# A pair's tail and third softmax layer moved from the attention lane to the head of the last layer's lane

### Which function is being tuned?

```
# L0: 32 query heads, 8 key heads of 8, additive mask
attn = softmax(q @ k.T / sqrt(8) + mask);  x = layernorm(attn @ v @ Wo + bo + x) * gamma + beta
# L1: 16 heads of 8 along 256 columns: softmax, then mean and std of v under it
mean = attn @ v;  std = sqrt(relu(attn @ v**2 - mean**2))
x = (masked_instance_norm(x) * std + mean) * mask
# L2: 16 heads of 16 over layernorm(ctx)
x = x + tanh(gate) * (softmax(q @ k.T * 16**-0.5) @ v @ Wo.T)
# L3: RWKV layer: token shift, five mixes, scan over 128 tokens per head, group norm, gate, then a channel mix
s = a + w_t * s;  out_t = r_t @ (u * a + s);  x = x + (groupnorm(out) * g) @ Wo.T
x = x + sigmoid(xr @ Wr.T) * (relu(xk @ Wk.T)**2 @ Wv.T)
```

### What was edited?

What stood in `attention` behind layer 1 becomes a generator of its own, `tail`: the sqrt of the variances, the turned mean and std, x2, the normed context, all of layer 2, and x3. In each round `tail(j - 1)` followed by `layer3(j - 1)` is threaded with `attention(j)`, which now ends with layer 1. The tail uses banks 4 to 7 only, its turned queries and keys lie in a part of A3, and its exps take one bank each. The turned x, ctx and mask come from DRAM, written there by the host ahead of the launch, and so do the columns for the first rows of the last layer. The copies X3L and STC go away. The first layer's products use banks 4 and 5; `turn_maxima(1)` waits for x3 of the pair before, as it did.

```diff
-        def turns(eng, order, attention, layer3):
+        def turns(eng, order, attention, tail, layer3):
+            def behind(j):
+                yield from tail(j, j == 0)
+                yield from layer3(j, False)
             for _ in attention(0, True):
                 pass
             for j in range(1, NPAIR):
-                a, b = attention(j, False), layer3(j - 1, False)
+                a, b = attention(j, False), behind(j - 1)
                 for step in order:
                     next(a if step == "A" else b)
-            for _ in layer3(NPAIR - 1, False):
+            for _ in behind(NPAIR - 1):
                 pass
...
+                sp.dma_start(CXT[:, :, :, :], tv[j]).then_inc(sem["cxt_in"], 16)
+                sp.dma_start(M0T[:, :, :], mtv[j]).then_inc(sem["m0t_in"], 16)
+            def first_rows(j):
+                for c in BOTH:
+                    sp.dma_start(STC3[:, c, :, :], tv[j, :, c, 0:NC, 0:2]).then_inc(sem["rows_in"], 16)
...
# TensorE, head of attention
-                for c in BOTH:
-                    turn_two(c, C[:, c, :])
-                    turn_two(c, X[:, c, :], D).then_inc(seq[c]["xc_t"], 1)
-                    yield
-                for c in BOTH:
-                    last = pe.transpose(PB[:, 3, D + P * c:D + P * c + P], M0[:, c, :], ID[:, :])
...
# TensorE, in the new tail
+                if not first:
+                    pe.wait_ge(sem["tr3"], at(j - 1, "tr3"))
+                    pe.wait_ge(sem["l3_done"], at(j - 1, "l3_done"))
                 for c in BOTH:
                     pe.wait_ge(seq[c]["c_hat"], at(j, "c_hat"))
-                    turn_two(2 + c, CH[:, c, :]).then_inc(seq[c]["c_t"], 1)
+                    turn_two(6 + c, CH[:, c, :]).then_inc(seq[c]["tail_pe"], 1)
...
+                for m in range(4):
+                    c, tg, bank = m // 2, m % 2, 4 + 2 * (m % 2)
...
+                def scores(u):
+                    for k in range(4):
+                        last = mm(PB[:, 6 + r, P * k:P * k + P], KT2[rows_, c, 4 * tg + k, :], QT2[rows_, c, 4 * tg + k, :], start=True, stop=True)
+                scores(0)
+                scores(1)
+                for u in range(8):
+                    if u < 6:
+                        scores(u + 2)
+                    products(u)
+                    yield
...
# ScalarE, in the new tail
-                for m in range(4):
-                    exp_pair(AT2 + m)
+                for u in range(8):
+                    act.wait_ge(sem["scores2"], at(j, "scores2", SCORES2["exp"] + u + 1))
+                    act.activation(PROB[:, u, :], PB[:, 6 + u % 2, :], ACT.Exp).then_inc(sem["exp_done2"], 1)
...
# VectorE, layer3
-                dve.tensor_copy(X3L[:, :, :], X3[:, :, :]).then_inc(sem["dve3"], 1)
-                dve.tensor_copy(STC3[:, :, :, :], STC[:, :, :, :]).then_inc(sem["x3_free"], 1)
```

More of the change, by code:

```diff
@@ L80 @@
 )
+TAIL_PE = {n: k + 1 for k, n in enumerate(("c_t", "ms_t", "x2_t", "proj2", "qn2_t", "kn2_t", "o_back2", "o_t2", "res2"))}
+TAIL_ACT = {"std1": 1, "ct2_sb": 3, "x2_sb": 4, "hi2": 7, "kt2_sb": 8, "o_raw2": 9, "ot2_sb": 10}
+MAX_READ2 = {"split": 5, "nm2": 6}
+SCORES2 = {"m_t2": 5, "exp": 5}
+EXP_DONE2 = {"exp": 2}
 PROJ3 = {n: k + 1 for k, n in enumerate(("wd3", "w3", "k3", "vt3", "v3", "r3", "g3"))}
@@ L204, in build @@
         ATR = T5
+        QT2, KT2 = (A3[:, 2 * n:2 * n + 2].rearrange("p d c b t -> p (d c b t)").bitcast(F16)
+                    .rearrange("p (c k t) -> p c k t", c=2, k=8) for n in range(2))
         GB = RUK[:, :, :, :].rearrange("p c b t -> p (c b t)")
@@ L274, in _ @@
             xv, cv, mv, ov = pair(x), pair(ctx_in), pair(mask0), pair(out)
+            tv, mtv = turned.rearrange("(j c) p n t -> j p c n t", c=2), pair(mask0_t)
             mxv = mask1.rearrange("(j c) o d -> j o (c d)", c=2)
@@ L367, in turn_packed, with packed @@
                 return last
-            def attention(j, first):
-                def packed(n, lo, qn, kn):
-                    for c in BOTH:
-                        pe.wait_ge(seq[c][lo], at(j, lo))
-                        turn_packed(2 + c, qn(c)).then_inc(seq[c]["packed_t"], 1)
-                        yield
-                        turn_packed(c, kn(c)).then_inc(seq[c]["packed_t"], 1)
-                        if c == 0:
-                            yield
+            def packed(j, lo, done, bank, qn, kn):
+                for c in BOTH:
+                    pe.wait_ge(seq[c][lo], at(j, lo))
+                    turn_packed(bank + 2 + c, qn(c)).then_inc(seq[c][done], 1)
+                    yield
+                    turn_packed(bank + c, kn(c)).then_inc(seq[c][done], 1)
+                    if c == 0:
+                        yield
+            def attention(j, first):
                 def maxima(base, n_pairs, unit_pair):
-                    layer = {AT0: 1, AT1: 2, AT2: 3}[base]
+                    layer = {AT0: 1, AT1: 2}[base]
                     for c in BOTH:
@@ L406, in attend @@
                     issued = 0
-                    layer = {AT0: 0, AT1: 1, AT2: 2}[base]
+                    layer = {AT0: 0, AT1: 1}[base]
                     pe.wait_ge(sem["m_sb"], at(j, "m_sb", 2 * layer + 1))
@@ L435, in turn_back, with out_turn, out_project @@
                     last.then_inc(seq[c]["o_back"], 1)
[L437 to L448, removed]
-                for c in BOTH:
-                    turn_two(c, C[:, c, :])
-                    turn_two(c, X[:, c, :], D).then_inc(seq[c]["xc_t"], 1)
-                    yield
-                pe.wait_ge(sem["m0_in"], at(j, "m0_in"))
-                for c in BOTH:
-                    last = pe.transpose(PB[:, 3, D + P * c:D + P * c + P], M0[:, c, :], ID[:, :])
[L456 to L461, removed]
+                def out_turn(c):
+                    pe.wait_ge(seq[c]["o_norm"], at(j, "o_norm", 1))
+                    turn_two(2 + c, ON[:, c, :]).then_inc(seq[c]["o_t"], 1)
+                def out_project(c):
+                    pe.wait_ge(seq[c]["ot_sb"], at(j, "ot_sb"))
+                    project(PB[:, 2 + c, D:2 * D], [OT[:, c, n, :] for n in range(NC)],
+                            [wcol("o0", n) for n in range(NC)], row("bo0")).then_inc(seq[c]["res"], 1)
+                pe.wait_ge(sem["cxt_in"], at(j, "cxt_in"))
+                for c in BOTH:
                     project(PB[:, 2 + c, 0:D], [CXT[:, c, 2 + n, :] for n in range(NC)], [wcol("q0", n) for n in range(NC)], row("bq0"))
@@ L504, in attention @@
                 if not first:
-                    for c in BOTH:
+                    for c in (1, 0):
                         pe.wait_ge(seq[c]["x3"], at(j - 1, "x3"))
@@ L589, in attention, with tail @@
                 yield
+            def tail(j, first):
+                yield
+                if not first:
+                    pe.wait_ge(sem["tr3"], at(j - 1, "tr3"))
+                    pe.wait_ge(sem["l3_done"], at(j - 1, "l3_done"))
                 for c in BOTH:
                     pe.wait_ge(seq[c]["c_hat"], at(j, "c_hat"))
-                    turn_two(2 + c, CH[:, c, :]).then_inc(seq[c]["c_t"], 1)
+                    turn_two(6 + c, CH[:, c, :]).then_inc(seq[c]["tail_pe"], 1)
+                yield
+                pe.wait_ge(seq[1]["o_norm"], at(j, "o_norm"))
@@ L593, in attention @@
                 for c in BOTH:
-                    yield
[L595 to L600, removed]
+                    pe.wait_ge(seq[c]["tail_act"], at(j, "tail_act", TAIL_ACT["std1"]))
@@ L601, in attention @@
+                    for a in range(2):
+                        pe.transpose(PB[:, 4 + c, P * a:P * a + P], MEAN[:, c, a, :], ID[:, :])
+                        last = pe.transpose(PB[:, 4 + c, D + P * a:D + P * a + P], STD[:, c, a, :], ID[:, :])
+                    last.then_inc(seq[c]["tail_pe"], 1)
+                    yield
                 for c in BOTH:
-                    pe.wait_ge(seq[c]["ct2_sb"], at(j, "ct2_sb"))
+                    pe.wait_ge(seq[c]["tail_act"], at(j, "tail_act", TAIL_ACT["ct2_sb"]))
@@ L610, in attention @@
+                    yield
                 for c in BOTH:
[L611 to L617, removed]
+                    pe.wait_ge(seq[c]["tail_act"], at(j, "tail_act", TAIL_ACT["x2_sb"]))
@@ L618, in attention @@
+                    project(PB[:, 6 + c, 0:D], [X2T[:, c, n, :] for n in range(NC)],
+                            [wcol("q2", n) for n in range(NC)]).then_inc(seq[c]["tail_pe"], 1)
+                    yield
+                yield from packed(j, "lo2", "tail_pe", 4, lambda c: QN2[:, c, :, :].rearrange("p a b -> p (a b)"), lambda c: KN2[:, c, :, :].rearrange("p a b -> p (a b)"))
                 yield
                 K2 = 3 * HD2 + 1
-                def l2_scores(bank, c, tg, keys_out):
+                for c in BOTH:
+                    pe.wait_ge(seq[c]["qt2_sb"], at(j, "qt2_sb"))
+                    pe.wait_ge(seq[c]["tail_act"], at(j, "tail_act", TAIL_ACT["kt2_sb"]))
@@ L629, in l2_scores @@
```

(153 more changed lines are left out.)

208 lines of the change are left out of this document (80 added, 128 removed).

### Where does the old version spend its time?

One profiled execution on the slowest core, in us unless ns is written; L12 is line 12 of the kernel. 1 busy time (PEld: TensorE's weight loads), 2 busy tenths in 40 slices (PEclk: granted clock), 3 DMA queues, 4 the chain that ended last, 5 costly groups with the idle time before them and its releaser, 6 DMA issues. The chain is left out here.

```text
span 1423.1 us, 20449 instructions
## 1 busy us (share of the span) xinstructions
PE 1043.4 (73%) x8419; PEld 614.7 (43%) x8419; DVE 864.7 (61%) x1576; ACT 715.5 (50%) x1002; POOL 221.0 (16%) x316
## 2 busy tenths in 40 slices
PE   3566688587876788677886788767885878867774
PEld 2232454255442554335542554335542455424433
DVE  5373367844785458854677547854678447765353
ACT  2626465364735556175654557265563557445211
POOL 0020013101230012200240012300132002400120
PEclk9567889697786879789795978878796888969676
DMA  5000000000000000000000000000000000000000
GB/s 181 5 10 8 1 5 3 16 1 8 5 10 9 1 9 5 10 9 8 5 10 9 1 8 5 10 9 0 12 1 18 1 9 2 1 0 1 8 0 7
DMA packets 16883, 14.99 MB, mean 11 GB/s; under 512 B 6067, under 2 KB 15763, under 8 KB 16534
## 3 DMA queue, kind: packets, MB, share of 16 engines
q1 hardware_dynamic: 16790, 13.69, 3.1%
HBM read 11.59 MB, written 2.10 MB: 10 GB/s over the span
## 5 line engine op out<-in xcount | busy, mean ns | idle before, releaser
L1265 DVE TENSOR_REDUCE NM<-PB 128x4 f32<-128x1024 f32 (+1 forms) x224 | 259.1, 1221 | 53.4 <-PE PB L488 38.1
L832 ACT ACTIVATE PROB<-PB 128x1024 f32<-128x1024 f32 x224 | 216.5, 1026 | 36.0 <-PE PB L562 27.4
L811 ACT ACTIVATE QT<-PB 128x1024 f16<-128x1024 f16 x48 | 46.5, 1021 | 220.1 <-PE PB L366 220.1
L553 PE MATMUL PB<-KT,QT 25*128 25x256 f16 x512 | 70.2, 374 | 75.9 <-DVE NM L1265 66.3
L1167 POOL TENSOR_TENSOR RSTD<-VE,NHALF 128x2 f32<-128x2 f32 x16 | 11.9, 746 | 689.0 <-DVE VE L1522 689.0
L1189 POOL TENSOR_TENSOR A<-A,RR 128x512 f32<-128x512 f32 x64 | 81.3, 1271 | 234.0 <-DVE A L1592 234.0
L1592 DVE TENSOR_TENSOR_SCAN A<-WS,A 128x512 f32<-128x512 f32 x64 | 103.8, 1621 | 2.2
L366 PE MATMUL PB<-IDH,QN 128*128 128x128 f16 x768 | 66.4, 246 | 48.7 <-DVE QN L1284 42.1
L811 ACT ACTIVATE PB<-M 128x1024 f32<-128x1024 f32 x64 | 65.1, 1025 | 61.7 <-DVE NM L1265 49.2
L570 PE MATMUL PB<-PROB,V 128*32 128x256 f32 x1024 | 87.0, 469 | 10.4 <-DVE EX L1436 9.9
L353 PE MATMUL PB<-A,W 128*128 128x256 f32 (+1 forms) x224 | 79.5, 513 | 3.8 <-DVE T L1560 3.8
(11 more groups left out here) (228 smaller groups left out, 2108.6 us busy)
## 6 DMA issues: line engine op xcount, KB each, us to landing
W<-in_wall SPq DMA_DIRECT2D x1, 2272.0 KB, 11.0
X<-in_x SPq DMA_DIRECT2D x8, 256.0 KB, 2.8
C<-in_ctx_in SPq DMA_DIRECT2D x8, 256.0 KB, 2.8
out_x<-OUT SPq DMA_DIRECT2D x8, 256.0 KB, 2.2
M<-in_mask SPq DMA_DIRECT2D x8, 128.0 KB, 2.1
W<-in_wall SPq DMA_DIRECT2D x1, 1024.0 KB, 7.7
W<-in_wall SPq DMA_DIRECT2D x1, 640.0 KB, 6.0
MXR<-in_mask SPq DMA_DIRECT2D x8, 64.0 KB, 3.2
```

What stands on the lines that cost most here:

```text
L553: last = mm(PB[:, bank + b, D * k:D * k + D], QT[rows_, c, 4 * a + tt, :], KT[rows_, c, tt:8:4, :], start=True, stop=True)
L811: return act.activation(o, a, ACT.Copy, scale=scale)
L832: act.activation(PROB[:, slot:slot + 2, :], PB[:, bank:bank + 2, :], ACT.Exp).then_inc(sem["exp_done"], 1)
L1265: dve.tensor_reduce(dst, PB[:, bank:bank + 2, :].rearrange("p b (h s) -> p b h s", s=width), X_AXIS, ALU.max, negate=True).then_inc(sem["m ...
```

### How long did it take before?

| | |
|---|---|
| median of 3 runs | 1441.98 us (1434.34 to 1442.04) |
| profiled execution | 1425.09 us, its span 1423.1 us |
| TensorE matmul busy | 1043.4 us (73%) |
| VectorE busy | 864.7 us (61%) |
| ScalarE busy | 715.5 us (50%) |
| GpSimd busy | 221.0 us (16%) |

### Did it help?

Change in run time: +7.3%.

| | before | after |
|---|---|---|
| median, measured side by side, 4 runs each | 1438.16 us | 1540.54 us (1536.00 to 1542.41) |
| ratio, with its 95% interval | | 1.0735 (1.0694 to 1.0776) |
| span of the profiled execution | 1423.1 us | 1534.2 us |
| mean granted TensorE clock | 0.803 | 0.762 |
| TensorE, VectorE, ScalarE busy | 1043.4, 864.7, 715.5 us | 1110.8, 885.0, 708.8 us |

What follows compares the result with a forecast made beforehand. Dependences inside the attention lane, no full engine, were taken to set the 164.7 us round. Stages of 44 and 108 us make 152, saving 89 us in seven rounds; less 17 for waits, 72 remain: 1370 us, between 1305 and 1440.

Steps and rivals of the forecast that it cites:

- the sizes of the two stages: In a steady round: tail beside the next pair's first layer up to its maxima 44 us, everything after it 108 us.
- tail and head side by side: Tail (33 us) and the next pair's first layer up to its maxima (34 us) overlap, taking 44 us.
- the rest of the round: Stage after the next pair's maxima, now holding all of the last layer: grows from 94 to about 108 us.
- The sum of 152 us: Steady round after the change, 44 plus 108 us: 12.7 us less than before, 89 in seven rounds.
- the 17 us allowed for waits: Whole kernel: 17 us taken off the gain for waits from the fixed order of the two lanes, leaving 72.
- the three stages of before: Old round: tail with third softmax layer 33 us, next pair's first layer up to its maxima 34, remainder 94.
- the joint stage: Tail beside the next pair's first layer up to its maxima: about 37 us of ScalarE work, put at 44 us.
- exps of one bank instead of two: In the tail: eight exps of one bank replace four of two, making its own chain some 2 us longer.
- Fill and drain: Kernel's start and end: fill shorter by the tail, drain longer by it, which cancels.
- The strongest other side: Tail plus last layer, 128 us alone, stretched beyond 165 us sets every round; 1480 us at 170 a round; chance 0.16.

### Why the prediction of 1370 us missed

**What bounds the kernel.** The prediction said that dependences inside the attention lane set the time and no full engine does. No engine is full in the kernel after either: TensorE's share is 73% before and 72% after. But the lane that sets the time is now the other one.

**The main cause.** The tail and the last layer are now one chain, and the next pair's tail can't start before the last layer of this pair has ended, as both use the same banks and the same lane. In steady rounds that chain takes 45.9 us for the tail, 129.2 us for the last layer and 5.8 us until the next tail begins, together 180.9 us, which is the whole round; the kernel before had 164.5 in the mean. The lane beside it isn't the later one: its maxima are ready 4.8 us ahead of the end of the tail, and its layer 1 ends 4.8 us ahead of the end of the last layer. Alone, at the end of the kernel, tail and last layer take 128.6 us. Before the change the last layer, 94 us alone, was spread over 160 to 166 us and its end lay 30 us or more inside the next pair's tail; it set nothing. Leaving four of the last layer's eight scans out of each kernel bears this out: the round got 3.4 us shorter after the change, 2.3 of them between the tail's end and the last layer's, and no shorter before it. With the turned inputs alone the kernel before took 0.989 of its time, so the loss is that of the moved tail and of the banks and order strings that come with it.

**The step that failed: the sizes of the two stages.** The prediction put tail and head side by side at 44 us in place of 33 and 34. They take 56.5 us from the end of layer 1 to the end of the tail. And it put the rest of the round at 108 us in place of 94, now that it holds all of the last layer. It takes 124.4. The sum of 152 us became 180.9 in the steady rounds and 178.9 in the mean of seven. 27 us times seven is 188; with the 17 us allowed for waits taken off, that is about the whole miss of 170 us. Some 26 us of it are a slip in the sum: the three stages of before add up to 161 us and not to the round of 164.7, so that 152 us of stages is 9 us less than before, and not 12.7.

The two failures have one form: a stage was sized by the longer of two chains with a little added, while TensorE has to fit the work of both. Where the two lanes ran threaded before, TensorE was busy 69.7 of 94 us, 74% of the stage. The forecast asked for 93 us of work in 108, 86%. The work of that stage was sized rightly (92.8 us measured), and at 74% again it takes 125 us, which is about what the stage takes. In the joint stage the work was mis-sized as well: of the round's 124.6 us of TensorE the forecast left it 31.6, and it has 43.8, at a granted clock of 0.73. In 44 us that would keep TensorE busy 99% of the time; at 74% it would take 59 us, and it took 56.5. This share was to be had from the rows of before. Why in-order engines don't get beyond it here, no run separates.

**The tail's own chain.** Two effects lie inside the 45.9 us. First, its exps of one bank instead of two, put at 2 us: alone, from x2 to x3, it takes 37.5 us at the end of the kernel after and took 35.6 in the first pair before. That is 1.9 us, though at granted clocks of 0.73 and 0.81, so that exps and clock aren't told apart. Second, the clock: two of its products, four matmuls each, take 3.62 and 2.22 us where each took 1.88 in a tail before, at a granted clock of 0.77 where it was 1.00 in that tail. Ahead of the 45.9 us, between the end of layer 1 and x2, there are 10.6 us where there were 0.7: TensorE finishes the last layer's last product, then does the next pair's first projections, and only then the turns of mean and std. TensorE's timeline of the kernel after in that stretch:

```profile
673.14 1.89 PE L379 MATMUL PB<-W,T 128*128 128x256 f32 x8
674.87 1.89 PE L379 MATMUL PB<-W,RR 128*128 128x256 f32 x8
676.60 1.03 PE L379 MATMUL PB<-W,CXT 128*128 128x256 f32 x4
...
681.17 0.61 PE L386 MATMUL PB<-ID,ON 128*128 128x128 f32 x4
...
682.06 0.28 PE L619 MATMUL PB<-ID,MEAN 128*128 128x128 f32 x1
```

Other order strings cut this to 4.7 us, and the stage behind x3 grew by 7: the round fell only to 179.2 us (1532.46 us in all). The wait is real, but taking most of it out left nearly all of the loss.

**The joint stage as such.** That head and tail can overlap was right: they take 56.5 us in place of 67, and the next pair's maxima are ready 4.8 us ahead of x3. Those 10.5 us were won and paid back in the next stage.

**Fill and drain.** They were said to cancel. The first x3 comes 13 us later and the drain is 3 us shorter, so 10 us were missed here.

**The strongest other side.** The prediction named it: slower, if the lane of tail and last layer, 128 us alone, is stretched beyond 165 us, with 1480 us at 170 us a round. The mechanism and the 128 us are what the runs show; the stretch is to 175 us, and the round to 181. It was given a chance of 0.16. The chain beside it is some 139 us long (47 us to the head's maxima and 91 from there to the end of layer 1, read from the fill, the first loads included). Threaded with it on engines in order, the last layer grew from 91.1 to 129.2 us, 1.4 times.

**What stays open.** How much of the stretch is TensorE's clock. The mean granted clock fell from 0.803 to 0.762, in the steady rounds from 0.82 to 0.77, and TensorE's busy time of a round rose from 127.2 to 136.8 us with fewer instructions. Time and clock move together between executions of one kernel: that of before took 1424.6 us on the core at 0.805 and 1445.9 at 0.789. But those of the kernel after without four scans took 1511.3 us at 0.792 and 1514.0 at 0.777, so no one price comes out of them. It is a part and not the whole: that kernel had 0.792, near the 0.803 of before, and its rounds still took 177.5 us against 164.5. Layer 1's maxima products written three times, which was meant to raise the clock, added 80 us of busy time and 32 us of span and left the mean clock at 0.759, so the clock's price wasn't isolated. Nor is it shown that no order of steps would bring the new lanes under 164.5 us: one other set of strings was tried on each kernel, and the one for the kernel before cost it 2%.

### What carries over to other kernels?

Before work moves from one lane to the other, write down each lane's chain, where its next start waits, and how long it takes alone; a lane with slack (here 94 us of work in 160) loses that slack when work is put ahead of it, and can come onto the path. Size a merged stage by the share of busy time that the same two lanes reached when threaded before, not by the longer chain; for the two stages here that gives 125 and 59 us against 124.4 and 56.5 measured, an estimate borne out in one kernel. Check that the stages of a sum add up to the round. And a control on the kernel before (the same work left out of both) tells a load from a link of the path in one pair of runs.

### What did the runs show of the hardware?

**A stretch that got busier and its clock.** With layer 1's maxima products (shape 25\*128) written three times, TensorE was busy 87% of a stretch of 25 us and its granted clock was 0.77. Written once, it was busy 56 to 59% of that stretch, and the clock was 0.80 in some rounds and 0.69 in others. What decided it, the runs don't separate.

**What the lower clock does to one chain.** Two products of the tail, four matmuls each of the same shape, in TensorE's timeline of the kernel after and then of the kernel before:

```profile
507.41 3.62 PE L379 MATMUL PB<-W,XH 128*128 128x512 f32 x4
...
511.92 2.22 PE L379 MATMUL PB<-W,XH 128*128 128x512 f32 x4
```

```profile
637.41 1.88 PE L353 MATMUL PB<-W,XH 128*128 128x512 f32 x4
...
639.35 1.88 PE L353 MATMUL PB<-W,XH 128*128 128x512 f32 x4
```

The granted clock is 1.00 from 635 to 646 us before, and 0.77 from 503 to 518 us after. The first four take 1.9 times as long, which is nearly the step between the two levels, 2.4 and 1.2 GHz. The Trainium skill, in "TensorE: Matmul & The Clock Gate", Part 1: The HAM clock gate, gives these two levels and says that the throttled one is the default, which activity releases. The trace agrees as to the ratio of the levels, with 3.62 against 1.88 us.

**VectorE instructions beside GpSimd.** Three groups of VectorE instructions run up to three times as long after the change at the same shape and source. One of them, with two inputs in SBUF, by its line (ns at least, median, at most), after and before:

```profile
L1354 DVE SCALAR_TENSOR_TENSOR XH<-XH,MV,BCR x16: 475/885/1390, 80.3 to 1316.7; 128x256 f32<-128x256 f32 x16
```

```profile
L1325 DVE SCALAR_TENSOR_TENSOR XH<-XH,MV,BCR x16: 476/480/485, 80.2 to 1234.4; 128x256 f32<-128x256 f32 x16
```

The long ones start beside a product on GpSimd. The kernel after, VectorE's and then GpSimd's timeline:

```profile
588.49 1.39 DVE L1354 SCALAR_TENSOR_TENSOR XH<-XH,MV,BCR 128x256 f32<-128x256 f32 x1 [0.67 <-POOL RSTD L1151]
```

```profile
588.42 1.18 POOL L1205 TENSOR_TENSOR A<-T,XNT 128x512 f32<-128x512 f32 x1
```

GpSimd's began 0.07 us earlier and ended at 589.60; VectorE's ended 0.28 us behind it, at 589.88. The Trainium skill, in "SBUF — State Buffer", section "SBUF: two separate sides", says that a VectorE instruction with two SBUF inputs and a GpSimd instruction that reads SBUF take one shared port pair in turn, each for its whole length. The trace fits a wait for the other's end, with 1.39 us for an instruction of 0.48 us alone; that it ended only 0.28 us behind is less than its own length, and spans on GpSimd are rough in these records. The three groups add 21.6 us to VectorE's busy time in the whole kernel; what of it reaches the end was not tried.
